# Issuing the query and key projection steps one half pass earlier in an early-fusion transformer layer

### Which function is being tuned?

```python
h = tok(x, ccm, ccm_bias, shifts, slopes, conv_w, conv_b)  # colour map, curve, one channel: 8 x 256 x 256
h = concatenate([h, txt], axis=1)                          # 8 x 384 x 256
h = h + attn(layernorm(h))
h = h + ffn(layernorm(h))                                  # top-2 of 8 experts, capacity 384 each

def attn(x, W_DKV, W_UK, W_UV, W_UQ, W_O):
    c_kv = x @ W_DKV                                       # 256 -> 64
    k = (c_kv @ W_UK).reshape(b, t, 16, 16)
    v = (c_kv @ W_UV).reshape(b, t, 16, 16)
    q = (x @ W_UQ).reshape(b, t, 16, 16)
    probs = softmax(causal(einsum('bqhd,bkhd->bhqk', q, k) / 4))
    return einsum('bhqk,bkhd->bqhd', probs, v).reshape(b, t, 256) @ W_O
```

### Which lines change?

`ahead` maps turn n, pass p and place to a step number i from 0 to 11; a step is issued where i lies in that range, as group k = i // 3 and stage i % 3. The change adds one to i in both kinds of turns.

```diff
     def ahead(n, p, place):
         b = n // 2 + (2 if n % 2 else 1)
-        i = 2 * p + place + (-4 if n % 2 else 4)
+        i = 2 * p + place + (-3 if n % 2 else 5)
         return (b, *divmod(i, 3)) if late(b) and 0 <= i < 12 else None
```

### What did one profiled run look like?

How to read it: one execution, slowest core, us unless ns; L and a number is a source line. 1 busy time by engine, 2 the same in 40 slices (tenths; PEclk the granted TensorE clock), 3 DMA queues, 4 the chain that set the end, 5 groups by cost and what they waited for, 6 DMA issues and landing times.

```text
span 669.6 us, 13929 instructions
## 1 busy us (share of the span) xinstructions
PE 620.5 (93%) x5184; PEld 517.3 (77%) x5184; DVE 400.6 (60%) x940; ACT 377.3 (56%) x818; POOL 393.0 (59%) x605
## 2 busy tenths in 40 slices
PE   2698999999999999999889899999999999999992
PEld 2365666666666666766569899999999999999992
DVE  4778777788988888668544234454455545544320
ACT  4357777777777775756631445545445545455440
POOL 3303333434646556465665499988877787788223
PEclk9988999999999999999996999999999999999997
DMA  6527565633524232371122623544444444442123
GB/s 226 159 56 191 171 200 171 180 107 85 172 75 126 61 96 86 101 239 36 42 71 82 211 99 79 143 106 107 89 94 90 98 108 111 106 108 47 19 24 39
DMA packets 66604, 73.86 MB, mean 110 GB/s; under 512 B 6312, under 2 KB 61586, under 8 KB 66536
## 3 DMA queue, kind: packets, MB, share of 16 engines
q1 hardware_dynamic: 56232, 59.45, 29.5%
q0 software_dynamic: 9504, 13.00, 11.2%
q10 hardware_dynamic: 800, 0.52, 0.3%
HBM read 31.62 MB, written 22.48 MB: 81 GB/s over the span
## 4 chain that ended last, share of the span: by engine, by line
PE 77%; DVE 5%; DMA 5%; ACT 4%; issue 4%; POOL 3%; ACTq 0%; SPq 0%; DVEq 0%; POOLq 0%
PE t_bank L1686 20%; PE bank L1701 14%; PE s_bank L1701 7%; PE bank L672 6%; PE t_bank L637 5%; PE s_bank L615 4%; PE t_bank L730 2%; PE s_bank L616 2%; PE t_bank L700 2%; PE s_bank L1671 2%; DVE g L1168 1%; PE t_bank L732 1%; POOL slot_rows L528 1%; DVE mx L1125 1%; PE t_bank L715 1%
## 5 line engine op out<-in xcount | busy, mean ns | idle before, releaser
L1648 DVE TENSOR_TENSOR hl<-h,hh 128x384 fp32r<-128x384 f32 x128 | 110.9, 872 | 149.0 <-ACT h L1611 149.0
L540 POOL TENSOR_SCALAR_AFFINE_SELECT pt<-pt 128x256 f32<-128x256 f32 x192 | 86.5, 457 | 149.5 <-ACT pt L930 110.5
L1125 DVE TENSOR_REDUCE mx<-s_bank 128x2 f32<-128x256 f32 (+2 forms) x192 | 122.5, 683 | 48.5 <-PE s_bank L616 48.2
L1608 ACT ACTIVATE hh<-t_bank 128x384 fp32r<-128x384 f32 x128 | 63.0, 492 | 134.1 <-PE t_bank L1686 131.9
L1561 POOL DMA_INDIRECT out<-yo,xr x48 | 74.8, 1558 | 61.2 <-ACT yo L1619 51.2
L930 ACT ACTIVATE pt<-t_bank 128x512 f32<-128x512 f32 x128 | 75.9, 600 | 35.9 <-PE t_bank L637 34.2
L1548 POOL TENSOR_TENSOR wl<-wr,wh 128x256 fp32r<-128x256 f32 x112 | 92.9, 864 | 1.2
L1686 PE MATMUL t_bank<-xh,wh 128*128 128x384 f32 x256 | 86.3, 337 | 0.9 <-DVE xl L1642 0.9
L1686 PE MATMUL t_bank<-xl,wh 128*128 128x384 f32 x256 | 85.9, 336 | 0.0
L1686 PE MATMUL t_bank<-xh,wl 128*128 128x384 f32 x256 | 85.9, 335 | 0.0
L615 PE MATMUL s_bank<-ks,qs 96*128 96x128 bf16 (+2 forms) x384 | 80.1, 278 | 2.8 <-DMA qs<-part 2.4
(11 more groups left out here) (188 smaller groups left out, 1349.3 us busy)
## 6 DMA issues: line engine op xcount, KB each, us to landing
wr<-in_w SPq DMA_DIRECT2D x16, 1024.0 KB, 6.5
qs<-part SPq DMA_DIRECT2D x96, 96.0 KB, 2.2
ks<-part SPq DMA_DIRECT2D x90, 96.0 KB, 2.3
slot_rows<-empty SPq DMA_DIRECT2D x4, 1560.0 KB, 9.0
xr<-slot_rows SPq DMA_DIRECT2D x16, 390.0 KB, 3.3
wr<-in_x SPq DMA_DIRECT2D x8, 768.0 KB, 5.5
out<-hid SPq DMA_DIRECT2D x8, 384.0 KB
qs<-mT ACTq DMA_DIRECT2D x64, 3.0 KB
```

Source lines behind the costliest of these rows:

```text
L540: pool.affine_select(out=blocks, in_=blocks, compare_op=ALU.is_ge, fill=0.0, base=0, pattern=[[0, 2], [1, P]], channel_multiplier=-1).then ...
L1125: ins = dve.tensor_reduce(mx[:, p // 2, j, 2 * (p % 2):2 * (p % 2) + 2], pair_region(s_bank, j), AX_X, ALU.max)
L1648: dve.tensor_tensor(hl[:, f, :], h[f % 2][:, :], hh[:, f, :].bitcast(F32), ALU.subtract).then_inc(hl_done, 1)
```

### How long did it take before?

| what | value |
|---|---|
| time, median of 3 runs | 667.8 us (667.08 to 671.36) |
| the profiled execution: its own time, its span | 671.36 us, 669.6 us |
| TensorE (PE) matmul, busy | 620.5 us, 93% |
| VectorE (DVE) busy | 400.6 us, 60% |
| ScalarE (ACT) busy | 377.3 us, 56% |
| GpSimd (POOL) busy | 393.0 us, 59% |
| chain that ended last, by engine | PE 77%, DVE 5%, DMA 5%, ACT 4%, issue 4% |
| L730, product of stage 0 for queries, in the stretch 100 to 345 us | 40 matmuls, 500 ns mean |
| L989, copy of a part out of a t_bank | 78, 493 ns mean |
| L964, one colour step on ScalarE, next to the change | 0.80 us |

### Faster or slower?

Change in run time: +1.2%.

| | before | after |
|---|---|---|
| time, median | 668.79 us (4 runs, 667.08 to 671.36) | 676.59 us (4 runs, 675.48 to 678.77) |
| ratio after to before | | 1.0124, 95% interval 1.0095 to 1.0152 |
| span of the profiled execution | 669.6 us | 673.6 us |
| TensorE busy in it | 620.5 us, 93% | 619.4 us, 92% |
| ScalarE busy in it | 377.3 us | 377.4 us |

The kernel got slower by 1.24%, some 8 us. The work is the same, and so are the busy times of TensorE and ScalarE; what changed on TensorE is waiting.

A forecast was written before the change was run, and what follows sets the result against it. The prediction took TensorE to bound the steady turns. Its sum was 667.8 + 6.0 (TensorE held in odd turns) - 0.9 (removed waits) = 672.9 us; it forecast 672.5 us, range 667.0 to 678.5 us.

The forecast's parts named there:

- TensorE bounds the steady turns, the work stays the same: Steady turns: TensorE busy 32.29 of 33.00 us at full clock; the change adds and removes no work.
- ScalarE idles 1.1 us for the product, and its next copy ends 1.6 us later: Pass 1 of odd turns: ScalarE waits 1.1 us, copies for 0.49 us; all that follows moves back 1.6 us.
- TensorE is held 1.2 us in each of five turns, 6.0 us: Second place of pass 2, odd turns: the step waits for ScalarE's copy until about 191.0 us; 5 x 1.2 = 6.0 us.
- ScalarE's delay may be absorbed: Pass 2 of odd turns: TensorE's other work absorbs the delay, only removed waits count, 666.9 us; no chance of its own.
- The late colour step also holds VectorE back, which may add a little: Odd turns: ScalarE's late colour step delays VectorE too, which may add a little; no size given.
- The removed waits give 0.9 us back and the even turns change little: Key product's waits behind ScalarE's copy, 0.9 us in four places, should go; even turns keep as many dependent pairs within passes.

### Why was the prediction right, and where it missed?

The main cause: one half pass earlier, the first query product and its copy stand ahead of an image colour step in ScalarE's program, in pass 1 of the odd turns. ScalarE waits 1.09 us for the 1.51 us product with ready work behind it, then runs late, and TensorE, the engine that bounds this part, waits 0.84 us for the following copy and 0.22 us for an exponential, once in each pair of turns. Shown by the changed kernel with the two colour steps put into that gap: it took 671.2 us where the kernel before took 671.0, so nearly all of the 1.24% came back. A second cause lies in the even turns. With the odd turns alone changed, a pair of turns took 39.33 us, against 38.64 before and 39.83 with the whole change: 0.69 us come with the odd turns and 0.50 us with the even ones. (Over the first five pairs, 3.9 and 2.3 us of 6.2 us.)

Point by point:

- "TensorE bounds the steady turns, the work stays the same": right. Busy times of TensorE and ScalarE moved by 1.1 us and 0.1 us, while a pair of turns went from 38.64 to 39.83 us.
- "ScalarE idles 1.1 us for the product, and its next copy ends 1.6 us later": right. It idled 1.09 us, and the copy that TensorE then needs ended 5.48 us after the start of the latent copy (ScalarE's copy of the latents, once in each pair of turns), against 3.90 us before. The Trainium skill, in "PSUM — Partial Sum Buffer", section "Engine vs sequencer instructions", calls ScalarE's and VectorE's queues strict FIFO; the trace agrees, in that a colour step of 0.80 us whose inputs were there waited 1.09 us behind a copy that couldn't run.
- "TensorE is held 1.2 us in each of five turns, 6.0 us": the mechanism right, the size too high. By the prediction's own times, 191.0 and 189.62 us, the wait is 1.4 us; it comes to 1.2 us only with the one step more, 0.17 us, that now stands ahead of that place, where the prediction had the same amount of work. The two measured waits sum to 1.06 us. From TensorE's product for the latents to the transposes of the maxima in the next even turn it took 13.38 us before and 14.46 us with the change; without the 0.17 us of that step, 0.91 us more. A wait of 0.31 us for VectorE's rows went away there, and small gaps of TensorE make up the difference. Of the 0.91 us, 0.22 us come back in pass 0 of the even turn, where two dependent steps no longer stand in one pass. So the odd turns cost 0.69 us a pair.
- "ScalarE's delay may be absorbed", the way to the other side: for the most part it isn't. With no step moved, 1.14 us of extra copies on ScalarE at this place lengthened the last two pairs of turns by 1.08 us each and the first five by 0.96 us on average.
- "The late colour step also holds VectorE back, which may add a little": VectorE did wait 1.15 us for it, but that adds nothing that was seen. With VectorE's step moved out of the way and the rest as changed, the ratio was 1.0122 against 1.0124.
- "The removed waits give 0.9 us back and the even turns change little": this is the step that failed. The wait of the key product behind its copy, 0.2 us in each pair, did go, and yet the even turns cost 0.50 us a pair. The scores that start VectorE's unbroken work of 11.8 us come 0.81 us later than with the even turns left alone. One step of 0.17 us moved ahead of them; most of the rest are small gaps of TensorE around the product's new place. TensorE has 0.68 us less to do or to wait for beside VectorE's work, the removed wait among it, but it then stands before VectorE's last result, a sum that frees a PSUM bank, and waits there, 0.35 to 0.49 us in each of the last three pairs. When VectorE's index searches for the routing were moved out of that work, the work got 0.19 us shorter and so did the pair of turns. No run took the whole wait away; that the gaps come from the product's place is read from two traces and not shown by a run, and why they arise stays open.

The sum had +5.1 us; the first five pairs show 6.2 us more, and the measured medians differ by 7.8 us, with an interval of the ratio that reaches down to 6.4 us. The time of 676.6 us lies in the range of 667.0 to 678.5 us, on its upper side. It is 4.1 us above the forecast of 672.5 us: 1.0 us of it because the kernel before came to 668.8 us with one more run, 0.4 us because the forecast was set below its own sum of 672.9 us, 1.1 us by the five pairs, and 1.6 us without a place. That the sum of 5.1 us came so near to the 6.2 us is in part luck: the odd turns made 3.9 us of it, and the even turns made up for what they lacked. These 1.6 us, between 6.2 and 7.8 us, have no place in the traces: the part behind the last of these pairs was 0.5 us longer, but that part differs by up to 2.4 us between the traces of the eight kernels (405.7 to 408.1 us), and the opening of the two profiled executions differs in its granted clock.

### What carries over to other kernels?

When an instruction moves up in an in-order engine's program, don't ask whether that engine has room, but when the instruction's input comes and what stands behind it: the cost is the idle time in front of it plus its own length, for all that follows. Filling exactly that gap with ready work (here two colour steps, 0.7 us from one to the next) took TensorE's waits there away. And before counting a removed wait as gain, look for an engine without a break in the same stretch, here VectorE's 11.8 us of work. Where the bounding engine must wait for that work's end, time saved beside it is lost again, and what delays its start delays all.

### What did the runs show of the hardware?

ScalarE's instructions overlap: the colour step lasts 0.80 us, but two of them in a row, in the kernel with the colour steps first, take 1.51 us, 0.71 us from start to start. The Trainium skill, in "ScalarE: Activation LUTs", section "What ACT_TABLE_LOAD costs", has 186 ns + 0.833 ns an element, 93 ns more for each per-partition pointer operand, and an overlap of 93 ns back to back. For 512 elements with two such operands that is an estimate of 799 ns, which agrees with the 0.80 us of the trace; for the part copies of 384 elements it is an estimate of 506 ns, against 490 ns measured.

The granted clock in the first 75 us differed from one execution to another (0.93 and 0.98 in the two profiled ones above), worth 2.7 us by the time of the first latent copy (72.28 and 69.61 us). Of the eight kernels' traces, the four with 0.93 have that copy at 72.3 to 72.7 us, the three with 0.98 at 69.6 to 70.4 us, and the one with 0.95 at 71.35 us. Kernels with the odd turns changed are in each group, so the change doesn't decide it. The granted clock is at 1.00 in the steady turns of the kernels before and after. For a change of this size the span of one execution can mislead, where a period inside the steady part repeats better: the last three are all 38.64 us in the kernel before and 39.94, 39.83 and 39.83 us in the kernel after. The kernel with the extra copies on ScalarE has the widest spread, 39.53 to 39.82 us.
